# Layer-0 conditional attention: scores in pairs of row groups, values in fours of column groups, two expert loads moved

### What is the reference?

```python
def _L0_cond_ref(hidden_states, attention_precision, Wq, Wk, Wv, Wo):     # x: (8, 128, 256)
    q, k, v = proj(hidden_states, Wq), proj(hidden_states, Wk), proj(hidden_states, Wv)   # (8, 16, 128, 16)
    q = q * jnp.minimum(attention_precision, 4.0)[:, None]
    scores = jnp.einsum('bhqd,bhkd->bhqk', q, k) / np.sqrt(HEAD_DIM)
    scores = jnp.where(causal, scores, jnp.finfo(scores.dtype).min)
    attn = jax.nn.softmax(scores, axis=-1)
    out = jnp.einsum('bhqk,bhkd->bqhd', attn, v).reshape(b, s, D_MODEL)
    return jnp.einsum('bsd,ed->bse', out, Wo)
...
x = x + _L0_ffn_ref(_L0_cond_ref(x, ...), ...)
```

### What does the change do?

Scores: at every even unit the matmuls of two units (two row groups, 32 rows apart) are issued alternately, into bank 0 and bank 3; odd units issue none. Values: the 16 matmuls of the four units of a sequence are issued together, cycling through the four column groups, once per sequence; their output bank is 2 (it was 3). So that four units' transposed probabilities can wait for that, `cprobsT` now has eight places, of which six lie in the space of the third weights of the last two experts; those two 512 KB loads are issued behind the last conditional attention instead of near the start.

```diff
--- before.py
+++ after.py
@@ -225,11 +225,11 @@
             if t_ == 0:
                 uses += [("xT", 2), ("cq", 0), ("ck", 2), ("cv", 3)]
             if 0 <= v_ < NU:
-                uses.append((("cS", v_), 0))
+                uses.append((("cS", v_), (0, 3)[v_ % 2]))
             if 0 <= v_ - 1 < NU:
                 uses.append((("cT", v_ - 1), 2))
-            if v_ - 2 in (0, 4):
-                uses.append((("cO", (v_ - 2) // 4), 3))
+            if v_ - 2 in (3, 7):
+                uses.append((("cO", (v_ - 2) // 4), 2))
             uses += {7: [(("cY", 0), 2)], 10: [(("xn", 0), 2)], 11: [(("cY", 1), 2)], 12: [(("xn", 1), 2)]}.get(t_, [])
         Ac = Banks(uses, [0] * 8, PAIRS)
         uses = [(("fv", 0), 5), (("fv", 1), 1)]
@@ -255,7 +255,12 @@
 
         cprobs = kv_new[:, 0:6, :].rearrange("p (r a) d -> p r (a d)", r=3)
         y_keep = kv_new[:, 6:8, :]
-        cprobsT = masked
+        late_w3 = w13[:, 1, E0 - 2:E0, :, :].rearrange("p e c n -> p (e c) n")
+
+        def cprobsT(n):
+
+            return late_w3[:, n, :] if n < 4 else masked[:, n % 2, :] if n < 6 else late_w3[:, n - 6, :]
+
         def xn2_of(i):
 
             return kv_old[:, 6:8, :] if isinstance(i, int) and i == PAIRS - 1 else kv_old[:, 0:2, :]
@@ -270,7 +275,6 @@
 
         cond_max = sem("cond_max_ready")
         cond_probs = sem("cond_probs_ready")
-        cond_pv = sem("cond_pv_done")
         cond_inv = sem("cond_inverse_sums_ready")
         cond_scaled = sem("cond_probs_scaled")
         cv_zero = sem("cond_v_zeroed")
@@ -335,31 +339,31 @@
 
         def pe_cond_scores(i, n):
             pe, te = nc.tensor, nc.tensor
-            s, j = n // 4, n % 4
+            s = n // 4
             if n == 0:
                 drained(pe, Ac, i, "cq")
                 drained(pe, Ac, i, "ck")
-            b = claim(Ac, i, ("cS", n))
+            b = [claim(Ac, i, ("cS", n)), claim(Ac, i, ("cS", n + 1))]
             for fc in range(2):
-                last = te.matmul(b[:, fc * 256:(fc + 1) * 256], cqT[32 * j:32 * j + 32, fc, s * P:(s + 1) * P],
-                                 ckT[32 * j:32 * j + 32, fc, :, s * P:(s + 1) * P], start=True, stop=True)
-            last.then_inc(full_sem(Ac, ("cS", n)), 1)
-
-        def pe_cond_values(i, n):
+                for m in range(2):
+                    r = 32 * ((n + m) % 4)
+                    last = te.matmul(b[m][:, fc * 256:(fc + 1) * 256], cqT[r:r + 32, fc, s * P:(s + 1) * P],
+                                     ckT[r:r + 32, fc, :, s * P:(s + 1) * P], start=True, stop=True)
+                    if fc == 1:
+                        last.then_inc(full_sem(Ac, ("cS", n + m)), 1)
+
+        def pe_cond_values(i, s):
             pe, te = nc.tensor, nc.tensor
-            s, j = n // 4, n % 4
-            if n == 0:
-                drained(pe, Ac, i, "cv")
-            drained(pe, Ac, i, ("cT", n))
-            b = claim(Ac, i, ("cO", s)) if j == 0 else bank[3]
-
+            drained(pe, Ac, i, ("cT", 4 * s + 3))
+            b = claim(Ac, i, ("cO", s))
             for fc in range(2):
-                f = fc * P + j * 32
                 for par in range(2):
                     q = 2 * fc + par
-                    last = te.matmul(b[32 * j:32 * j + 32, fc * P:(fc + 1) * P], cv[:, par, s, f:f + 32],
-                                     cprobsT[:, n % 2, q * P:(q + 1) * P], start=(par == 0), stop=(par == 1))
-            last.then_inc(cond_pv if j < 3 else full_sem(Ac, ("cO", s)), 1)
+                    for j in range(4):
+                        f = fc * P + j * 32
+                        last = te.matmul(b[32 * j:32 * j + 32, fc * P:(fc + 1) * P], cv[:, par, s, f:f + 32],
+                                         cprobsT(4 * s + j)[:, q * P:(q + 1) * P], start=(par == 0), stop=(par == 1))
+            last.then_inc(full_sem(Ac, ("cO", s)), 1)
 
         def pe_cond_late(i, t_):
 
@@ -485,7 +489,7 @@
                     pe_values_proj(it, 1)
                 if t_ == 0 and cond:
                     pe_cond_proj(it + 1)
-                if cond and 0 <= v < NU:
+                if cond and 0 <= v < NU and v % 2 == 0:
                     pe_cond_scores(it + 1, v)
                 if ffn:
                     for r in ropes_of(t_):
@@ -500,8 +504,8 @@
                     pe_tail(it - 1, t_)
                 if tail and t_ == 3:
                     pe_logits(it - 1)
-                if cond and 0 <= v - 2 - lag < NU:
-                    pe_cond_values(it + 1, v - 2 - lag)
+                if cond and v - 2 - lag in (3, 7):
+                    pe_cond_values(it + 1, (v - 2 - lag) // 4)
                 if ffn and 0 <= u - 2 < NU:
                     pe_ffn_out(it, u - 2)
                 if ffn and 0 <= u - 1 < NU:
@@ -677,7 +681,7 @@
                 if ffn and 0 <= u - 1 < NU:
                     dve_copy(Af, it, ("fT", u - 1), probsT[:, (u - 1) % 2, :])
                 if cond and 0 <= v - 1 - lag < NU:
-                    dve_copy(Ac, it + 1, ("cT", v - 1 - lag), cprobsT[:, (v - 1 - lag) % 2, :])
+                    dve_copy(Ac, it + 1, ("cT", v - 1 - lag), cprobsT(v - 1 - lag))
                 if ffn:
                     for r in ropes_of(t_):
                         dve_rope_add(it, r)
@@ -1897,7 +1901,7 @@
 
             next_x(0)
             for w, n in enumerate(("w1", "w3")):
-                for e in range(E0):
+                for e in range(E0 - 2 * w):
                     sp.dma_start(w13[:, w, e, :, :], t[n][e, :, :].rearrange("(c p) n -> p c n", p=P)).then_inc(expert_w_loaded, 16)
 
             sp.wait_ge(zero_ready, 1)
@@ -1910,6 +1914,8 @@
 
 
             filled(sp, Ac, PAIRS - 1, ("cY", 1))
+            for e in range(E0 - 2, E0):
+                sp.dma_start(w13[:, 1, e, :, :], t["w3"][e, :, :].rearrange("(c p) n -> p c n", p=P)).then_inc(expert_w_loaded, 16)
             sp.dma_start(w1_1, t["l1w1"].rearrange("e (c p) n -> p e c n", p=P)).then_inc(l1_loaded, 16)
             sp.dma_start(norm_w[:, 0:NQK * HD1], t["qk_scale"].rearrange("(o n) -> o n", o=1).broadcast_to([P, NQK * HD1])).then_inc(l1_loaded, 16)
```

### What did one profiled run look like?

One profiled execution on the slowest core, in us unless ns is written; L12 is line 12 of the kernel. 1 busy time (PEld: TensorE's weight loads), 2 busy tenths in 40 slices (PEclk: granted clock), 3 DMA queues, 4 the chain that ended last, 5 costly groups with the idle time before them and its releaser, 6 DMA issues. The chain is left out here.

```text
span 851.3 us, 12185 instructions
## 1 busy us (share of the span) xinstructions
PE 725.7 (85%) x3210; PEld 498.2 (59%) x3211; DVE 498.1 (59%) x1748; ACT 300.1 (35%) x985; POOL 300.4 (35%) x298
## 2 busy tenths in 40 slices
PE   4969899999999999889359999983726999899997
PEld 3547677676767777667236666651213566657565
DVE  2434776378746776557427777752755746455464
ACT  0425465366535563544101111111312251523312
POOL 0222653242223222510377775007867113031110
PEclk9689799999999999999679999996775999899799
DMA  8896000000000000104713221113101000000000
GB/s 305 294 385 223 1 1 1 13 2 1 1 27 0 0 0 24 59 2 149 245 51 105 55 60 51 39 38 86 38 26 51 7 0 1 14 0 13 0 12 13
DMA packets 44947, 50.99 MB, mean 60 GB/s; under 512 B 8366, under 2 KB 37563, under 8 KB 44642
## 3 DMA queue, kind: packets, MB, share of 16 engines
q1 hardware_dynamic: 40002, 43.96, 15.6%
q0 software_dynamic: 4896, 6.47, 2.9%
HBM read 34.79 MB, written 16.52 MB: 60 GB/s over the span
## 5 line engine op out<-in xcount | busy, mean ns | idle before, releaser
L793 POOL TENSOR_TENSOR swapped<-swapped,const 128x512 f32<-128x512 f32 x40 | 50.6, 1271 | 113.1 <-ACT swapped L738 113.0
L1052 PE MATMUL bank<-experts_w_w,xT 128*128 x184 | 88.8, 607 | 2.1 <-DVE xT L1094 2.1
L395 PE MATMUL bank<-normedT,ffn_wq_wo 128*128 128x256 f32 x256 | 64.8, 400 | 2.9 <-DVE ffn_qT L573 2.6
L798 POOL TENSOR_TENSOR kv_new<-kv_new,kv_old 128x512 f32<-128x512 f32 x32 | 33.2, 1039 | 95.8 <-DVE kv_old L691 95.8
L429 PE MATMUL bank<-ffn_wq_wo,ffn_oT 128*128 128x256 f32 x256 | 62.8, 388 | 0.7 <-ACT ffn_oT L779 0.7
L1540 POOL TENSOR_TENSOR probs<-probs,ffn_row_inv 128x512 f32<-128x512 f32 x24 | 24.9, 1039 | 104.7 <-DVE ffn_row_inv L1745 104.7
L703 ACT ACTIVATE probs<-probs,neg_max 128x128 f32<-128x128 f32 x128 | 49.8, 390 | 30.9 <-DVE neg_max L524 29.4
L395 PEld LDWEIGHTS bank<-normedT,ffn_wq_wo 128*128 128x128 f32 x256 | 48.4, 197 | 19.3 <-issue 9.1
L1820 ACT ACTIVATE probs<-masked_scores,neg_max 128x256 f32<-128x256 f32 x64 | 31.9, 500 | 71.4 <-DVE neg_max L1716 71.3
L703 ACT ACTIVATE kv_new<-kv_new,kv_old 128x128 f32<-128x128 f32 x128 | 49.8, 390 | 14.8 <-DVE kv_old L524 14.3
L429 PEld LDWEIGHTS bank<-ffn_wq_wo,ffn_oT 128*128 128x128 f32 x256 | 46.0, 190 | 10.7 <-issue 3.6
(11 more groups left out here) (254 smaller groups left out, 1623.6 us busy)
## 6 DMA issues: line engine op xcount, KB each, us to landing
routed_rows<-kv_old SPq DMA_DIRECT2D x17, 512.0 KB, 7.2
experts_w_w<-in_w SPq DMA_DIRECT2D x16, 512.0 KB, 10.2
ffn_wq_wo<-in_w SPq DMA_DIRECT2D x8, 512.0 KB, 5.8
x_in<-routed_rows SPq DMA_DIRECT2D x23, 128.0 KB, 2.0
expert_rows<-cond_v_masked SPq DMA_DIRECT2D x23, 128.0 KB, 1.7
ffn_wq_wo<-in_wq SPq DMA_DIRECT2D x1, 2048.0 KB, 10.4
ffn_wq_wo<-in_wo SPq DMA_DIRECT2D x1, 2048.0 KB, 15.7
x_in<-in_x SPq DMA_DIRECT2D x4, 256.0 KB, 6.4
```

Source lines behind the costliest of these rows:

```text
L395: last = nc.tensor.matmul(b[:, i * 256:(i + 1) * 256], w, xnT[:, k, :], start=(k == 0), stop=(k == KC - 1))
L793: g.tensor_tensor(sw, sw, sin_b.unsqueeze(1).broadcast_to([P, 4, P]), ALU.mult).then_inc(sin_ready, 1)
L798: g.tensor_tensor(pr, pr, cinv[:, n % 3, :].unsqueeze(2).broadcast_to([P, 4, P]), ALU.mult)\
L1052: last = te.matmul(b[:, :], rowsT[:, k % 2, q, :], w13[:, w, bass.ds(e, 1), q, :], start=(q == 0), stop=(q == KC - 1))
```

### What were the times without the change?

| what | value |
|---|---|
| median of 3 runs | 853.58 us (848.84 to 866.15) |
| span of the profiled execution | 851.3 us |
| TensorE busy in the span | 725.7 us, 85% |
| VectorE, ScalarE, GpSimd busy | 498.1, 300.1, 300.4 us |
| values matmuls, L360 | 256 records, from 31.8 to 328.4 us |
| scores matmuls, L344 | 128 records |

### What was expected?

TensorE was taken to set the time where the change acts. Steady passes -24, first pass -3, waits +8 and +5 sum to -14 us, from 853.58 to 840 us; 8 times in 10 between 828 and 857.

### Did it help?

Run time went up by 2.8%.

The changed kernel is slower: 877.89 us (median of 4 runs, 873.65 to 881.41) against 854.34 us for the kernel before (its three runs and one more); the ratio is 1.0275, with a 95% interval of 1.0234 to 1.0315. The forecast was 840 us.

The account below looks back on a forecast made before the run.

Parts of the forecast that it names:

- Do neighbouring matmuls in different row or column groups overlap?: On TensorE: a pair of scores falls from 2.1 to 1.3 us, four units' values from 4.0 to 1.6.
- The wait for bank 2: First sequence's values: TensorE waits for VectorE's copy of the fifth unit's transposes, 2.6 us a pass, 8 us in three.
- New waits in the steps without values: Second attention's output matmuls move up 1 us and wait for a copy: 0.2 us or more a step, about 5 us.
- A saved microsecond of TensorE: Where the change acts, at granted clock 1.00, a microsecond off TensorE's order is first worth a microsecond.
- The moved loads: The moved expert loads need few microseconds and are wanted by the experts much later: cost nothing.
- The first pass: First pass of the pipeline, mostly latency: expected to lose 3 us more.
- the steady passes' work: Overlapped scores and values take 8 us off each pass, 24 us off three steady passes.

### Why was the prediction wrong?

**The main cause.** The change took about 10 us of TensorE's work out of each steady pass (a pass in which both attentions run), and the pass got 3.0 to 5.2 us longer, because that work had covered waits for VectorE. Uncovered, they leave TensorE idle for 2.6 to 3.0 us at two places in each pass, and the work behind each then runs near half its clock. With the idle time filled by matmuls whose result nobody uses, the three passes were 16.9 us shorter, although VectorE released TensorE no earlier: that is the clock's part. The kernel was 23.6 us slower in the medians; in the two traces the spans differ by 21.3 us, and layer 0's pipeline alone ended 21.5 us later. With the two waits and the loads mended together the pipeline ended 5.7 us ahead of the kernel before.

**Do neighbouring matmuls in different row or column groups overlap? Forecast: partly. Right, and more than forecast.** Two units' scores were put at 1.3 us and took 1.06 us from start to start (1.13 us in duration), four units' values at 1.6 us and took 1.08 us at the full clock, against 2.1 and 4.0 us one after the other. That is 4 x 1.05 + 2 x 3 = 10 us of a pass where 8 were forecast. The Trainium skill, on its page "TensorE: Matmul & The Clock Gate" (section "Measured speedup vs the span model"), gives 2.38 times for three column groups and 3.07 for four row groups. The trace of the changed kernel has other counts of groups, 3.7 times for four column groups (4.0 / 1.08) and 2.0 for two row groups (2.1 / 1.06), and agrees that the groups overlap.

**The wait for bank 2, forecast at 2.6 us a pass: right.** Grouping put the first sequence's values into the bank from which VectorE still had to copy the fifth unit's transposes, and TensorE waited 2.65, 2.60 and 2.60 us. Moving the grouped values behind the second attention's matmuls removed it, and the passes were 4.2, 3.1 and 3.7 us shorter. So the wait had cost about 1 us more than its own length, the slow stretch behind it.

**New waits in the steps without values, "0.2 us or more a step, about 5 us in all": too small, and in the wrong place.** The forecast let the second attention's output matmuls move up by 1 us in each such step. The largest wait came where no output matmuls stand yet, in the step of the fourth unit, which has lost both its scores and its values: 3.02 us in the first steady pass, 2.77 in the others. With the bank's, all waits of the second steady pass rose from 4.0 to 11.9 us, 7.9 against the 10 us saved; 4.3 were forecast. Nearly all of the saving was handed back before the clock is counted.

**A saved microsecond of TensorE was priced as a microsecond of time at the full clock: the step that failed.** The forecast took the durations of rows with a granted clock of 1.00, kept that clock for the changed kernel, and charged a wait with no more than its own length. In the second steady pass of the changed kernel 6.69 us behind one wait ran at 0.57 and 4.44 us behind the other at 0.62, which makes 4.6 us; filling both waits gave back 4.4 us of the same pass. In the account of that pass the work is -10, the waits +7.9 and the clock +4.4 to +4.6: about +2 us, where +3.0 were measured. Without the clock the account, -2.1, comes near the forecast's -8 + 4.3 = -3.7, but by luck: a saving put 2 us too small met waits put 3.6 us too small. With both waits filled the three steady passes took 4.4 us less than in the kernel before, and with the waits left open 12.5 us more: the clock turned the sign.

**The moved loads, "nothing": wrong.** They are wanted late, but they were issued 1.9 us ahead of the scatter of routed rows, and the scatter's data landed 3.7 us later. VectorE waited 8.16 us for it instead of 4.51, TensorE 3.63 us, and the last pass grew by 4.9 us. With the loads one place later it was 3.4 us shorter again, and with the two long waits mended too all of it came back (81.08 us, 81.46 before). That the transfers share the same engines is the reading of the order and the times; the runs do not show which part of the path was full.

**The first pass, forecast 3 us shorter, was 4.2 us longer.** Before the change TensorE's granted clock rose there from 0.50 to 0.99 at 38.57 us; in the changed kernel it stayed at 0.50 to the end of the pass. Of the 4.2 us 3.3 lie behind the start of the last unit's transposes: from there to the end of the pass it took 9.26 us before and 12.51 after. In that stretch four records of the output projection take 2.05 instead of 1.10 us, and the last values come in one batch behind the last transpose. With the scores put back as they were, and the values still grouped, the pass took 64.14 us, against 61.65 before and 65.85 after the change, again at 0.50 and with 11.76 us in that stretch. So undoing the paired scores gave back 1.7 of the 4.2 us; how the rest divides between the clock and the batch, and why the clock did not rise, stays open.

In sum the forecast was -24 for the steady passes' work, -3 for the first pass, +8 and +5 for waits, -14 in all. Measured: the three steady passes +12.5 where -11 were forecast, the first +4.2, the last +4.9.

### What carries over to other kernels?

Before work is taken from the engine that sets the time, look for what that work hides. In the step read for the forecast the copy that TensorE's next matmul needed had ended only 0.85 us before TensorE came to it (109.98 and 110.83 us), and of the 10 us saved a pass 7.9 became waiting. On TensorE a wait of some 2.6 us was followed by several microseconds near half the clock. Grouping small matmuls pays (3.7 times and 2.0 times here), but place the group where what it needs has long been drained, and leave each step some work: with the scores in every step, and the grouped values in a bank of their own, the passes were 2.5 us shorter than before at a clock of 1.00, although the whole kernel, 867.24 us, was not faster. A load that is wanted late should not be issued just ahead of a short transfer that is wanted now.

### What was not expected of the hardware?

The code behind layer 0's pipeline is the same in all kernels, and its time was not: 430.4 us behind the changed kernel, 430.7 before, 444.1 with the extra matmuls and 446.3 with the scores put back. The granted clock differs with it. The same 40 us of layer 1, by their place behind the pipeline's end, in the kernel before and with the extra matmuls (columns: PE, PEld, DVE, ACT, POOL, clock, DMA share, GB/s):

```profile
660.00:700.00 40.00, 36.60 (x176) 23.94 (x176) 23.47 (x99) 15.20 (x45) 5.12 (x8) 1.00 0.01 4
```
```profile
665.00:705.00 40.00, 38.48 (x154) 23.73 (x153) 21.91 (x87) 13.33 (x36) 2.89 (x6) 0.80 0.01 4
```

So a stage that ended 16.5 us earlier shortened the profiled execution by only 2.9 us. Part of this changes from one execution to the next: the kernel before, run seven times beside four of the variants, took 852.55 to 872.60 us, with a mean granted clock from 0.922 down to 0.900. What makes the clock of that later code fall was not found; for a change of under 2% here the passes of the trace say more than the whole time.
